# Tally stage of a graph network kernel: one-hot batches of 16 steps made and handed over in halves of eight

## The diff under test

Each batch is made in two halves of eight steps. VectorE issues four instructions per batch in place of two, each of half the size, in the order hot, wide, hot, wide. The first half of batch n is made once the first half of batch n-2 has been stepped through, the second half once its second half has. TensorE waits for the two one-hots of a half ahead of step 0 and again ahead of step 8. The buffers keep their size and number.

```diff
-                    else:
-                        dve.wait_ge(stepped, (n - 1) * (BATCH // 4))
-                    cols = bass.ts(n, BATCH)
-                    for j, (made, w, lowest) in enumerate(((hot, P, SW + 2), (wide, WIDE, 0))):
-                        tt(by_two(made[:, par, :, :]), over(k.ramp[:, lowest:lowest + w], BATCH, w),
-                           k.twice[:, j, cols, :].unsqueeze(2).to_broadcast([P, BATCH, w // 2, 2]), ALU.is_equal
-                           ).then_inc(hot_ready, 1)
+                    for part in range(2):
+                        steps = slice(part * BATCH // 2, (part + 1) * BATCH // 2)
+                        if not isinstance(n, int) or n >= 2:
+                            dve.wait_ge(stepped, (n - 2) * (BATCH // 4) + (part + 1) * (BATCH // 8))
+                        cols = bass.ds(n * BATCH + steps.start, BATCH // 2)
+                        for j, (made, w, lowest) in enumerate(((hot, P, SW + 2), (wide, WIDE, 0))):
+                            tt(by_two(made[:, par, steps, :]), over(k.ramp[:, lowest:lowest + w], BATCH // 2, w),
+                               k.twice[:, j, cols, :].unsqueeze(2).to_broadcast([P, BATCH // 2, w // 2, 2]), ALU.is_equal
+                               ).then_inc(hot_ready, 1)
...
-                    pe.wait_ge(hot_ready, 2 * n + 2)
                     for s in range(BATCH):
+                        if s % (BATCH // 2) == 0:
+                            pe.wait_ge(hot_ready, 4 * n + 2 + 4 * s // BATCH)
```

## The computation

```python
x = x + gcn(layernorm(x), edges)       # sum over neighbours, scaled by degree
x = x + slice_attention(layernorm(x))
x = x + sage(layernorm(x), edges)      # two mean aggregations
x = x + top1_experts(layernorm(x))
# each aggregation is a segment sum over the edge list:
#   jax.ops.segment_sum(m[dst], src, num_segments=N)
```

## Baseline

| | |
|---|---|
| median of 3 runs | 4458.35 us (4456.27 to 4464.19) |
| profiled execution, own time | 4458.16 us |
| its span | 4456.7 us |
| mean granted TensorE clock | 0.897 |
| busy over the span: PE, PEld, DVE, ACT | 80%, 56%, 68%, 32% |
| first and last `wide` of the tally | 530.7 and 1382.3 us |
| busy from 529 to 1395 us: PE, DVE, ACT | 581.9, 762.5, 659.0 us |
| mean granted clock in stretches of 50 us there | 0.82 to 1.00 |

### Its profile

How to read it: one execution, slowest core, us unless ns; L and a number is a source line. 1 busy time by engine, 2 the same in 40 slices (tenths; PEclk the granted TensorE clock), 3 DMA queues, 4 the chain that set the end, 5 groups by cost and what they waited for, 6 DMA issues and landing times. The chain is left out here.

```text
span 4456.7 us, 56764 instructions
## 1 busy us (share of the span) xinstructions
PE 3549.7 (80%) x17082; PEld 2489.4 (56%) x17151; DVE 3024.4 (68%) x4039; ACT 1429.7 (32%) x2622; POOL 675.2 (15%) x597
## 2 busy tenths in 40 slices
PE   3521266666665999999799988999978999959997
PEld 2311122222223666666566746888845888848887
DVE  8999888888896343343387636777743777765665
ACT  4300277777776222222132220000011111114443
POOL 6700200000000000000022050000021000015664
PEclk8655598988998999999899899999989999979999
DMA  2000155555556777677400137777756999953331
GB/s 76 0 0 0 48 186 186 194 181 180 191 190 200 226 238 236 224 238 236 141 0 0 50 125 283 293 301 306 296 204 252 335 336 336 337 183 103 94 87 47
DMA packets 452378, 795.64 MB, mean 179 GB/s; under 512 B 21381, under 2 KB 416735, under 8 KB 432798
## 3 DMA queue, kind: packets, MB, share of 16 engines
q1 hardware_dynamic: 411298, 719.52, 46.5%
q0 software_dynamic: 20976, 55.40, 4.4%
q10 hardware_dynamic: 19980, 19.27, 1.2%
HBM read 575.83 MB, written 221.01 MB: 179 GB/s over the span
## 5 line engine op out<-in xcount | busy, mean ns | idle before, releaser
L786 PE MATMUL acc<-wide,hot 128*128 128x512 bf16 x2140 | 581.1, 421 | 282.5 <-ACT acc L742 115.9
L997 PE MATMUL cS<-m_parts,turned 128*128 128x512 f32 x2401 | 707.4, 416 | 0.8
L695 DVE TENSOR_TENSOR wide<-ramp,twice 128x8192 bf16<-128x8192 bf16 x138 | 609.8, 4418 | 0.0
L786 PEld LDWEIGHTS acc<-wide,hot 128*128 128x128 bf16 x2208 | 232.3, 105 | 631.1 <-issue 491.1
L1746 PE MATMUL fA<-u_parts,f_piece 128*128 128x512 f32 x2401 | 556.0, 392 | 20.8 <-DMA f_piece<-counts 20.7
L1980 PE MATMUL rA<-u_parts,r_piece 128*128 128x512 f32 x2401 | 546.6, 390 | 14.3 <-DMA r_piece<-counts 14.3
L1746 PEld LDWEIGHTS fA<-u_parts,f_piece 128*128 128x128 f32 x2401 | 451.6, 189 | 116.0 <-DMA f_piece<-counts 22.2
L1980 PEld LDWEIGHTS rA<-u_parts,r_piece 128*128 128x128 f32 x2401 | 451.8, 188 | 109.6 <-DMA r_piece<-counts 15.6
L930 DVE CAST turned<-cT 128x512 fp32r<-128x512 bf16 x294 | 202.5, 689 | 417.1 <-PE cT L984 415.8
L997 PEld LDWEIGHTS cS<-m_parts,turned 128*128 128x128 f32 x2401 | 408.5, 190 | 56.5 <-DVE turned L930 4.5
L739 ACT ACTIVATE line<-acc 128x1024 f32<-128x1024 f32 (+1 forms) x343 | 318.2, 928 | 178.9 <-PE acc L786 177.9
(11 more groups left out here) (367 smaller groups left out, 4698.6 us busy)
## 6 DMA issues: line engine op xcount, KB each, us to landing
rows<-counts SPq DMA_DIRECT2D x49, 3200.0 KB, 12.3
counts<-line SPq DMA_DIRECT2D x270, 512.0 KB, 2.9
r_piece<-counts SPq DMA_DIRECT2D x75, 1536.0 KB, 8.6
f_piece<-counts SPq DMA_DIRECT2D x25, 3200.0 KB, 10.9
f_piece<-counts SPq DMA_DIRECT2D x25, 3072.0 KB, 10.0
r_piece<-counts SPq DMA_DIRECT2D x25, 1664.0 KB, 8.8
h_raw<-in_L_ffn_w SPq DMA_DIRECT2D x16, 1024.0 KB, 6.4
rest<-p_res POOLq DMA_DIRECT2D x14, 896.0 KB, 5.1
```

Source lines behind the costliest of these rows:

```text
L695: tt(by_two(made[:, par, :, :]), over(k.ramp[:, lowest:lowest + w], BATCH, w), k.twice[:, j, cols, :].unsqueeze(2).to_broadcast([P, BATCH, ...
L786: last = nc.tensor.matmul(places[:, bass.ds(slot, 1), :].rearrange("p a n -> p (a n)").bitcast(fp32), hot[:, par, s, :], wide[:, par, s, : ...
L997: last = nc.tensor.matmul(pS[par][:, :, :].rearrange("p a d -> p (a d)"), tile[:, n, :], m_parts[:, b, :, :].rearrange("p a d -> p (a d)") ...
```

## Expected

Three engines share the tally nearly evenly, TensorE's 834 us ahead of VectorE's 778. Starvation of 24 up to perhaps 55 us removed, 7 us added, 4 us gained at the ends: about 30 us off, 4428 us (4400 to 4455).

## Measured

Run time stayed within half a per cent, down by 0.3%.

The changed kernel takes 4441.95 us (median of 9 runs, 4440.09 to 4448.44) against 4458.35 us before: ratio 0.997, 95% interval 0.996 to 0.998, or 16.4 us less. The direction was forecast; the size was not: 30 us were expected and the time lies well inside the stated range, but only about half of the gain came.

What follows compares the result with a forecast made beforehand.

Steps and rivals of the forecast that it cites:

- What bounds the tally: Tally: three engines share it nearly evenly; TensorE needs 718 us plus 115.9 us of bank waits, about 834, VectorE 778.
- The longer idle stretch: TensorE ahead of a batch: idle 2.70 us instead of 1.45, taken to come once per round, 1.25 us more.
- VectorE's waits: VectorE waiting for TensorE to give a one-hot buffer back in the tally: most of 95.3 us expected to vanish.
- The starvation removed: TensorE waiting for VectorE's one-hots in the tally: 24 us up to perhaps 55 us expected to go.
- The lower figure, 24 us: Tally: true starvation by VectorE, from TensorE's about 834 us out of the 858 us for 138 batches.
- VectorE's added instructions: Two more VectorE instructions per batch in the tally: 0.08 us net each, 22 us in all, mostly hidden.
- TensorE's second wait: TensorE's added wait in each tally batch: perhaps 0.05 us per batch, 7 us in all, a guess.
- Bank waits: TensorE's waits for cleared banks in the tally, 115.9 us: expected to stay, perhaps to grow a little.
- The ends: Start and end of the tally: half a batch gained at each, some 4 us together.

## Afterwards

### Why the prediction had the direction right and the size wrong

**The main cause of the measured 16 us** is that TensorE no longer waits for one-hots. Its sequencer's records show 18.9 us of such waiting before and 2.5 us after, 16.4 us less. (That this equals the measured gain to the tenth is luck: the other terms, summed below, happen to cancel.) With halves given back early but TensorE waiting once per batch as before, the kernel took 4443.89 us against 4454.99; there the one-hot wait fell by 16.1 us and no other term of TensorE's time moved by more than 1.4 us. That this is all there was to gain is shown by the kernel before with VectorE's work on the wide one-hots halved (290 us less work): it came to 0.9973 of the time (0.9963 to 0.9983), the change to 0.997 (0.996 to 0.998). Halving VectorE's work on top of the change brought nothing that can be measured (0.9964, interval 0.9954 to 0.9974).

- **What bounds the tally: right.** The forecast began with three engines that share the tally nearly evenly, and put TensorE ahead of VectorE: 718 us of its own and 116 us of waits for banks that ScalarE clears. The records give 223.3 us of loads and 495.4 us of step issue, 719 us, and 120 us of bank waits. The longer idle stretch that it took to come once per round (1.25 us more) is there too: the load at the head of a round takes 0.99 us on the mean, the one for the round's second batch 2.26. In the runs with VectorE's work halved VectorE waited 340 to 362 us for nothing lost.
- **VectorE's waits: too much expected.** Most of its 95.3 us of waiting for a buffer was to vanish; 60.8 us stayed. VectorE's idle time is the length of the tally less its own work: from its first to its last one-hot the time fell by 17 us, its work grew by 17, and so its idle time fell by 34 (95.7 to 61.2). It could not fall further while TensorE and ScalarE set the length.
- **The starvation removed: the step that failed.** It was put at 24 us "up to perhaps 55", because some long idle stretches of TensorE ahead of a batch might be waits for one-hots; the sum of 30 us took 33 us of it (33 less 7 for the second wait, plus 4 at the ends). Those stretches are in the main loads of six words into registers (median 1.5 us, up to 2.9 us), during which the sequencer issues nothing. There were 18.9 us of one-hot waits, of which 16.4 were removed. The profile's view of idle time ended by VectorE gave 102.5 us before and 92 after, and even 133 us with VectorE's work halved; the true waits were 18.9, 2.5 and 2.2 us. The lower figure, 24 us, made from TensorE's own pace, was the better one; with it alone the sum would have been about 21 us off.
- **VectorE's added instructions: right.** 22 us forecast, 17 us measured (5.60 against 5.48 us per batch), and hidden. The Trainium skill, page "Vector Engine (DVE) Microarchitecture Reference", section "Measured stream behaviour on trn2", gives about 75 ns per instruction after queue overlap, measured on streams of 32-bit integers; the trace agrees, here for bf16: 154 ns from the durations (687 ns at 1024 elements, 2287 at 4096), less 87 ns by which neighbours overlap, is 67 ns.
- **TensorE's second wait: too small as work.** It was guessed at 7 us. Its register work is 0.12 us per batch, 16 us in all. A wait for a count already reached, put alone into the kernel before, cost 7 us (2 to 13); that the guess matches this is luck.
- **Bank waits: the wrong way.** They were to stay or grow a little. They fell from 120.1 to 103.3 us, by as much as the second wait added. All three kernels that have the second wait together with the early handing over show this pair (bank waits 103 to 108 us, issue 512), and with early giving back alone there is neither (121 and 496 us). So the added work seems to be spent inside stretches in which TensorE would have waited for ScalarE anyway. That reading is drawn from the sums and is not shown: with one more wait put alone into the kernel before, issue grew by the same 16.5 us and bank waits fell by 4.4 only.
- **The ends: right in the sum.** Half a batch was to be gained at each end, 4 us together. TensorE's first weight load now comes 3.2 us after VectorE's first one-hot, not 5.8, and the last weight load stands 0.6 us ahead of VectorE's next work, not 1.1: 3.2 us, nearly all of it at the start.

The measured sum is -16.4 (one-hot waits) - 16.8 (bank waits) + 16.2 (second wait) + 4.4 (longer loads) - 3.2 (ends) = -15.8 us; from VectorE's first one-hot to its first work behind the tally the two profiled executions show 864.7 and 848.8 us, -15.9. Why the loads took longer is open.

What remains large in the tally after the change is the register load, 228 us in the 845 us of TensorE's stretch. The Trainium skill, page "Runtime: NRT & Kernel Launch", section "Instruction fetch mechanics", says of a TENSOR_LOAD that it takes about 200 ns per register, there for loads from HBM by the runtime. Here the words come from `slots` in SBUF, and the means are 1.63 us for six and 3.18 us for twelve, 0.27 us per word in both: on the mean the trace agrees with a cost per word, at a somewhat higher rate. A single load does not follow it: six words took 0.81 to 2.9 us.

### What to carry to other kernels

Before believing that one engine waits for another, check what its sequencer did in the gap: an idle stretch that ends just after a semaphore arrived may be a register load that ran all through it, and then a faster producer gains next to nothing. The quickest test is to let the producer do half its work and see whether the time moves; here it moved by 0.3%, and that was the ceiling of any better hand-over of one-hots. Here finer hand-over was cheap for the engine off the path and its second wait cost 0.12 us of register work per batch on the engine that issues, so where one side of it (giving back or handing over) already ends the starvation, the other need not be added.

### What was not expected of the hardware

- A load of six words into TensorE's registers took 0.81 to 2.9 us, and its place in the loop went with it: at the head of a round, right behind the loop's branch, 0.99 us on the mean (0.81 to 1.78), for the round's second batch 2.26 us (1.47 to 2.90), in the changed kernel 1.03 and 2.29. One load of twelve words at the head of a round took 3.18 us, as long as those two together (3.25). Whether the place in the loop, the address or something else makes the difference was not settled.
- Joining two stops of TensorE into one of twice the length saved hardly any load time (218.6 against 223.3 us) and cost 86 us: bank waits grew by 75 us and one-hot waits by 23, against 15 us less of loads and issue.
